# Weights split into high and low parts on TensorE and ScalarE instead of GpSimd

**Profiler page.** The page is one execution under the profiler, slowest core; times in us unless marked ns, Lnnn a source line. Parts: engine busy times, 40 slices in busy tenths (PEclk is TensorE's granted clock), DMA queues, the critical chain, the costliest instruction groups (busy, mean ns, idle before and its releaser), DMA issues.

```text
span 260.2 us, 3904 instructions
## 1 busy us (share of the span) xinstructions
PE 250.7 (96%) x1272; PEld 211.0 (81%) x1272; DVE 197.5 (76%) x472; ACT 178.7 (69%) x336; POOL 95.6 (37%) x138
## 2 busy tenths in 40 slices
PE   6898989999999999999999999999999999999994
PEld 5898866888888888888888888888888888887883
DVE  4999899899985989778986898598958784335222
ACT  2289287698758984888488857887589844866430
POOL 2368461977913190309230652147060006000000
PEclk9869599999999999999999999999999999999999
DMA  6999800060020002000100002000200020002002
GB/s 209 418 401 397 337 3 0 4 242 0 3 81 0 0 3 82 1 0 3 48 32 3 0 0 82 4 0 0 83 0 0 0 83 0 1 1 83 0 0 81
DMA packets 9332, 17.45 MB, mean 67 GB/s; under 512 B 864, under 2 KB 5088, under 8 KB 9184
## 3 DMA queue, kind: packets, MB, share of 16 engines
q1 hardware_dynamic: 8880, 16.78, 17.5%
q10 hardware_dynamic: 432, 0.43, 0.5%
HBM read 13.01 MB, written 4.19 MB: 66 GB/s over the span
## 4 chain that ended last, share of the span: by engine, by line
PE 86%; DVE 10%; DMA 1%; issue 1%; ACT 1%; POOL 0%; DVEq 0%; POOLq 0%
PE ps_h L1056 12%; PE ps_h L1058 11%; PE ps_ff L1056 11%; PE ps_h L1057 11%; PE ps_ff L1058 11%; PE ps_ff L1057 11%; PE ps_p L1056 3%; PE ps_p L1099 3%; PE ps_p L1058 3%; PE ps_p L1057 3%; PE ps_q L1148 2%; PE ps_q L1138 2%; DMA pk<-in_pk 1%; DVE stats_a L462 1%; DVE z L530 1%
## 5 line engine op out<-in xcount | busy, mean ns | idle before, releaser
L879 ACT ACTIVATE h<-ps_h,pk 128x512 f32<-128x512 f32 x64 | 44.4, 694 | 53.6 <-PE ps_h L1058 44.2
L609 DVE TENSOR_TENSOR hl<-h,hh 128x512 fp32r<-128x512 f32 x64 | 43.7, 689 | 28.1 <-ACT hh L880 27.3
L1056 PE MATMUL ps_h<-vh,w1l 128*128 128x512 f32 x128 | 51.9, 405 | 0.7 <-DVE vl L603 0.6
L1056 PE MATMUL ps_ff<-hh,w2l 128*128 128x512 f32 x128 | 51.2, 400 | 0.0
L1058 PE MATMUL ps_h<-vh,w1h 128*128 128x512 f32 x128 | 50.4, 394 | 0.0
L1058 PE MATMUL ps_ff<-hh,w2h 128*128 128x512 f32 x128 | 50.3, 393 | 0.0
L1057 PE MATMUL ps_h<-vl,w1h 128*128 128x512 f32 x128 | 50.2, 392 | 0.0
L1057 PE MATMUL ps_ff<-hl,w2h 128*128 128x512 f32 x128 | 49.9, 390 | 0.0
L880 ACT ACTIVATE hh<-ps_h,pk 128x512 fp32r<-128x512 f32 x64 | 44.1, 689 | 0.0
L1056 PEld LDWEIGHTS ps_h<-vh,w1l 128*128 128x128 f32 x128 | 24.1, 188 | 6.2 <-DVE vl L603 1.1
L1058 PEld LDWEIGHTS ps_ff<-hh,w2h 128*128 128x128 f32 x128 | 24.1, 188 | 5.6
(11 more groups left out here) (153 smaller groups left out, 467.0 us busy)
## 6 DMA issues: line engine op xcount, KB each, us to landing
y<-in_xt SPq DMA_DIRECT2D x8, 512.0 KB, 12.2
xs<-in_xr SPq DMA_DIRECT2D x7, 512.0 KB, 12.7
out_y<-y SPq DMA_DIRECT2D x14, 256.0 KB, 2.5
wall<-in_wall SPq DMA_DIRECT2D x1, 1280.0 KB, 10.4
w<-in_w SPq DMA_DIRECT2D x2, 512.0 KB, 9.1
h<-in_w SPq DMA_DIRECT2D x2, 512.0 KB, 12.6
wall<-in_wall SPq DMA_DIRECT2D x3, 256.0 KB, 5.7
xs<-in_xr SPq DMA_DIRECT2D x2, 256.0 KB, 3.9
```

The lines of the kernel that those rows point to most:

```text
L609: dve.tensor_tensor(hl[:, f % HS, :], h[:, f % HS, :], hh[:, f % HS, :].bitcast(F32), ALU.subtract)\
L879: act.activation(h[:, f % HS, :], ps_h[:, f % 2, :], ACT.Gelu_apprx_tanh, bias=vec(V_B1 + f))
L1056: pe.matmul(dst, wl, ah, start=start, stop=False)
```

**Timings so far.**

- median of 3 runs: 262.05 us (261.84 to 262.38)
- the profiled execution's own time: 262.02 us
- its span, first to last instruction: 260.2 us
- busy share of the span: TensorE, VectorE, ScalarE, GpSimd: 96%, 76%, 69%, 37%
- mean granted TensorE clock, share of full speed: 0.974
- granted clock from 10 to 20, 20 to 30, 30 to 35 us; 35 to 240: 0.66, 0.75, 0.82; 1.00
- VectorE busy, 10 to 20 and 20 to 30 us: 9.64 and 9.83 of 10
- ScalarE busy, 10 to 20 and 20 to 30 us: 7.53 and 5.61 of 10

**Reference program.**

```python
mod = t @ Wm + bm                      # 6 vectors of 256 per sequence
y_mod = _ln(y) * (1 + scale_a[:, None]) + shift_a[:, None]
# _s5: Lam_bar = exp(Lam * exp(log_step)); B_bar = ((Lam_bar - 1) / Lam)[:, None] * (B_re + 1j * B_im)
#      xs[t] = Lam_bar * xs[t - 1] + B_bar @ u[t];  2 * Re(xs @ C) + D_diag * u
a_y = _s5(y_mod, ...)
y = y + gate_a[:, None] * a_y
cond = t @ Wc + bc                     # scale_c, shift_c
y_norm = _ln(y) * (1 + scale_c[:, None]) + shift_c[:, None]
y_mod = y_norm * (1 + scale_ff[:, None]) + shift_ff[:, None]
h = jax.nn.gelu(y_mod @ W1 + b1)
return y + gate_ff[:, None] * (h @ W2 + b2)
```

**Modification.** TensorE makes the low parts of `w1` and `w2` in PSUM: the identity times the weight in fp32, plus the negated identity times the high part in fp32r. ScalarE copies each from PSUM into `w1l` or `w2l`. The low parts of B and C go from GpSimd to VectorE, and ten small constants (128x1) from VectorE to GpSimd. GpSimd makes the negated identity, in a slot of `hh`. The conversions of the last two chunks of `w1` go ahead of the first group's scan on ScalarE, four of thirteen fillers leave TensorE, and the orders of VectorE, ScalarE and TensorE are new, in the start-up and in the loop.

```diff
+        minus_ident = hh[:, 1, 0:P]
 # GpSimd
+            pool.tensor_scalar(minus_ident[:, :], ident[:, :], -1.0, None, ALU.mult).then_inc(pool_consts, 1)
             rstd_of_x(0)
-            pool.wait_ge(b_high, 1)
-            pool.tensor_tensor(btl[:, :, :], bt[:, :, :], bth[:, :, :].bitcast(F32), ALU.subtract).then_inc(b_low, 1)
-            rstd_of_x(1)
             pool.wait_ge(re_dt_made, 1)
             pool.tensor_tensor(sc[:, 4:5], e_base[:, :], sc[:, 3:4], ALU.pow).then_inc(mag_raised, 1)
-            low_w1(0)
+            rstd_of_x(1)
+            pool.wait_ge(inverse_made, 1)
+            pool.tensor_tensor(sc[:, 18:19], vec(V_LR), sc[:, 17:18], ALU.mult).then_inc(inv_r_made, 1)
...
+            pool.wait_ge(k_i_made, 1)
+            pool.tensor_scalar(sc[:, 29:30], sc[:, 27:28], -2.0, None, ALU.mult).then_inc(k_i2_made, 1)
             rstd_of_x(2)
             normalise_x(1, 0)
             normalise_x(1, 1)
-            pool.wait_ge(c_high, 1)
-            pool.tensor_tensor(ctl[:, :], ct[:, :], cth[:, :].bitcast(F32), ALU.subtract).then_inc(c_low, 1)
-            low_w1(1)
-            low_w2(0)
+            rstd_of_y1(0)
             make_modulation()
-            low_w2(1)
-            rstd_of_y1(0)
-            low_w2(2)
             rstd_of_y1(1)
-            low_w2(3)
...
-            low_w1(2)
-            low_w1(3)
...
 # VectorE, start-up
+            dve.wait_ge(b_high, 1)
+            dve.tensor_tensor(btl[:, :, :], bt[:, :, :], bth[:, :, :].bitcast(F32), ALU.subtract).then_inc(b_low, 1)
...
+            low_u(0, 0)
+            low_u(0, 1)
+            stats_of_x(1, 0)
...
+            stats_of_x(1, 1)
+            rotate_sin(0)
+            rotate_cos(0, 0)
+            make_drive(0)
+            rotate_sin(1)
+            scan(0)
...
+            dve.wait_ge(c_high, 1)
+            dve.tensor_tensor(ctl[:, :], ct[:, :], cth[:, :].bitcast(F32), ALU.subtract).then_inc(c_low, 1)
+            scan(1)
...
             rotate_cos(1, 0)
-            normalise_first_y1(0)
+            normalise_first_y1(1)
             stats_of_x(2, 0)
-            normalise_first_y1(1)
+            low_v(0, 0)
+            stats_of_x(2, 1)
+            low_v(0, 1)
             rotate_sin(2)
             rotate_cos(1, 1)
+            add_skip(1, 0)
             make_drive(2)
-            low_v(0, 0)
             scan(2)
-            low_v(0, 1)
...
 # ScalarE
+            def low_w(n):
+                act.wait_ge(w_summed, n + 1)
+                if n < N_CHUNK:
+                    act.activation(w1l[:, n].rearrange("p k c -> p (k c)"), ps_ff[:, n % 2, :], ACT.Copy).then_inc(w1_low, 1)
+                else:
+                    c = n - N_CHUNK
+                    act.activation(w2l[:, 2 * c:2 * c + 2].rearrange("p k c -> p (k c)"), ps_ff[:, n % 2, :], ACT.Copy)\
+                       .then_inc(w2_low, 1)
...
+            low_w(1)
+            high_w2(2)
             act.preload_act_table(ACT.Gelu_apprx_tanh)
+            low_w(2)
+            high_w2(3)
             high_u(1, 0)
-            high_w2(2)
             high_u(1, 1)
+            low_w(3)
             make_skip(1, 0)
-            high_w2(3)
             make_skip(1, 1)
+            low_w(4)
+            low_w(5)
+            make_v(0, 0)
             swap_drive(1, 0)
-            swap_drive(1, 1)
-            make_v(0, 0)
             high_v(0, 0)
             make_v(0, 1)
             high_v(0, 1)
-            high_w1(2)
-            swap_scanned(2)
+            swap_drive(1, 1)
+            low_w(6)
+            low_w(7)
             gelu(0, 0)
 # TensorE
+            def sum_low_w(n):
+
+                if n < N_CHUNK:
+                    pe.wait_ge(w1_high, n + 1)
+                    w, wh = w1[:, n], w1h[:, n]
+                else:
+                    c = n - N_CHUNK
+                    pe.wait_ge(w2_high, c + 1)
+                    w, wh = w2[:, 2 * c:2 * c + 2], w2h[:, 2 * c:2 * c + 2]
...
+                pe.matmul(ps_ff[:, n % 2, :], ident[:, :], w.rearrange("p k c -> p (k c)"), start=True, stop=False)
+                pe.matmul(ps_ff[:, n % 2, :], minus_ident[:, :], wh.rearrange("p k c -> p (k c)"), start=False, stop=True)\
+                  .then_inc(w_summed, 1)
...
             modulate_scale()
+            modulate_shift()
             turn_x(0, 0)
+            modulate_drive()
+            turn_x(0, 1)
+            keep_busy(3)
+            sum_low_w(0)
+            sum_drive(0, 0)
+            sum_drive(0, 1)
             modulate_gate()
-            modulate_shift()
-            turn_x(0, 1)
-            modulate_drive()
-            sum_drive(0, 0)
-            keep_busy(3)
-            sum_drive(0, 1)
+            modulate_rest(0)
             keep_busy(4)
...
             sum_states(0, 0)
             sum_states(0, 1)
+            modulate_rest(4)
             turn_x(1, 0)
             turn_y1(0, 0)
             turn_x(1, 1)
+            sum_low_w(3)
             turn_y1(0, 1)
+            sum_low_w(4)
+            sum_low_w(5)
+            turn_yn(0, 0)
+            sum_drive(1, 0)
             keep_busy(7)
-            sum_drive(1, 0)
             keep_busy(8)
+            turn_yn(0, 1)
             sum_drive(1, 1)
-            turn_yn(0, 0)
-            keep_busy(9)
-            turn_yn(0, 1)
-            keep_busy(10)
-            keep_busy(11)
-            keep_busy(12)
+            sum_low_w(6)
+            sum_low_w(7)
             f1(0, 0)
...
```

More of the change, by code:

```diff
@@ L155, in cond_seq_kernel @@
         mag_made = sem("mag_made")
+        inverse_made = sem("inverse_made")
+        inv_r_made = sem("inv_r_made")
+        inv_i_made = sem("inv_i_made")
+        inv_r_signed = sem("inv_r_signed")
+        inv_i_signed = sem("inv_i_signed")
+        lb_r_made = sem("lb_r_made")
+        lb_i_made = sem("lb_i_made")
+        k_a_made = sem("k_a_made")
+        k_b_made = sem("k_b_made")
+        k_r_made = sem("k_r_made")
+        k_i_made = sem("k_i_made")
+        k_r2_made = sem("k_r2_made")
         k_i2_made = sem("k_i2_made")
@@ L158, in cond_seq_kernel @@
         zeros_made = sem("zeros_made")
+        gate_made = sem("gate_made")
+        w_summed = sem("w_summed")
         turns_made = sem("turns_made")
@@ L410, in _ @@
             rstd_of_x(0)
-            pool.wait_ge(b_high, 1)
-            pool.tensor_tensor(btl[:, :, :], bt[:, :, :], bth[:, :, :].bitcast(F32), ALU.subtract).then_inc(b_low, 1)
-            rstd_of_x(1)
             pool.wait_ge(re_dt_made, 1)
             pool.tensor_tensor(sc[:, 4:5], e_base[:, :], sc[:, 3:4], ALU.pow).then_inc(mag_raised, 1)
-            low_w1(0)
+            rstd_of_x(1)
+            pool.wait_ge(inverse_made, 1)
+            pool.tensor_tensor(sc[:, 18:19], vec(V_LR), sc[:, 17:18], ALU.mult).then_inc(inv_r_made, 1)
+            pool.wait_ge(inverse_made, 1)
+            pool.tensor_tensor(sc[:, 19:20], vec(V_LI), sc[:, 17:18], ALU.mult).then_inc(inv_i_made, 1)
+            pool.wait_ge(inv_i_made, 1)
+            pool.tensor_tensor(sc[:, 21:22], sc[:, 19:20], sign[:, :], ALU.mult).then_inc(inv_i_signed, 1)
+            pool.wait_ge(inv_r_made, 1)
+            pool.tensor_tensor(sc[:, 20:21], sc[:, 18:19], sign[:, :], ALU.mult).then_inc(inv_r_signed, 1)
+            pool.wait_ge(lb_i_made, 1)
+            pool.wait_ge(inv_i_signed, 1)
+            pool.tensor_tensor(sc[:, 24:25], sc[:, 23:24], sc[:, 21:22], ALU.mult).then_inc(k_a_made, 1)
+            pool.wait_ge(lb_r_made, 1)
+            pool.wait_ge(k_a_made, 1)
+            pool.tensor_scalar(sc[:, 26:27], sc[:, 22:23], sc[:, 18:19], sc[:, 24:25], ALU.mult, ALU.add)\
+                .then_inc(k_r_made, 1)
+            pool.wait_ge(lb_r_made, 1)
+            pool.wait_ge(inv_i_made, 1)
+            pool.tensor_tensor(sc[:, 25:26], sc[:, 22:23], sc[:, 19:20], ALU.mult).then_inc(k_b_made, 1)
+            pool.wait_ge(k_r_made, 1)
+            pool.tensor_scalar(sc[:, 28:29], sc[:, 26:27], sign[:, :], 2.0, ALU.mult, ALU.mult).then_inc(k_r2_made, 1)
+            pool.wait_ge(lb_i_made, 1)
+            pool.wait_ge(k_b_made, 1)
+            pool.wait_ge(inv_r_signed, 1)
+            pool.tensor_scalar(sc[:, 27:28], sc[:, 23:24], sc[:, 20:21], sc[:, 25:26], ALU.mult, ALU.subtract)\
+                .then_inc(k_i_made, 1)
+            pool.wait_ge(k_i_made, 1)
+            pool.tensor_scalar(sc[:, 29:30], sc[:, 27:28], -2.0, None, ALU.mult).then_inc(k_i2_made, 1)
             rstd_of_x(2)
@@ L692, in _ @@
             step('turn_up', dve.tensor_scalar(c(6), c(5), INV_TWO_PI, ROUND_TO_256TH, ALU.mult, ALU.add))
[L693 to L696, removed]
+            after('dt')
+            dve.tensor_tensor(c(3), lr, c(2), ALU.mult).then_inc(re_dt_made, 1)
             after('turn_up')
@@ L701, in _ @@
             step('tf', dve.tensor_scalar(turn_f[:, :], steps[:, :], c(7), None, ALU.mult))
+            stats_of_x(0, 1)
+            normalise_first_x(0)
             after('turn')
@@ L704, in _ @@
                 op1=ALU.add))
```

(182 more changed lines are left out.)

49 lines of the change are left out of this document (18 added, 31 removed).

**Outcome.** Run time went down by 1.5%.

The kernel takes 257.94 us (median of four runs, 257.78 to 259.52) against 262.22 us for the kernel before in the same measurement: the ratio is 0.985 with a 95% interval of 0.980 to 0.989. That is 4.3 us less between the medians and 4.0 between the means. Executions more than 1.5% above the fastest of the same kernel are left out of the medians and ratios of the experiments. The profiled execution took 258.06 us, with a span of 256.3 us.

What follows compares the result with a forecast made beforehand. VectorE was taken to set the start of the feed-forward part, and gapless TensorE work the stretch from there to its last matmul. Terms of -2.7, -1.7, +2 and +0.5 gave about -1.9, so 260.1 us, range 257.6 to 262.3.

Steps and rivals of the forecast that it cites:

- The frame: Feed-forward part: TensorE works without a gap, so the end moves with its start; the reordered loop neither gives nor takes.
- The collisions: VectorE ahead of the feed-forward part: two ops and a cast slowed beside GpSimd's weight subtractions; removal gains about 2.7 us.
- The term for the order around v: VectorE: scan, product and sum go behind v's last low part, one statistic comes ahead; 1.7 us gained.
- The cost of the late drive sum: TensorE's low part and filler ahead of the first drive sum start the rotation about 2 us later.
- The +0.5 for ScalarE's new work ahead of v: Six of ScalarE's eight copies and two conversions stand ahead of v, costing perhaps 0.5 us.
- strongest counter-case: Identity products at low clock, ScalarE's queue the chain to v: feed-forward starts 1.5 us later, 263.5 us; slower given 0.15.

**Why the prediction was right in its direction and too small by half.**

The prediction was 260.1 us with a range of 257.6 to 262.3; the kernel took 257.94, a gain of 4.1 us on the 262.05 it was made from, where 1.9 was summed. The main cause is the collisions of GpSimd's two-input subtractions with VectorE's two-input ops: taking two of these subtractions away in the kernel before gave 2.3 us. The other 1.7 us or so aren't traced to one cause; they hang on TensorE's clock in the newly ordered start-up, which the identity sums (TensorE's products that make the low parts) keep high. That the time fell inside the range is partly luck: 1.7 us were counted as won and 2.5 as lost in terms that came out at 0 to 1 and at 0, so two errors nearly cancelled, and the clock wasn't in the sum.

- **The frame was right.** It said that the end moves with the start of the feed-forward part and that the loop neither gives nor takes. The start moved from 42.83 to 38.44 us, the last matmul from 255.61 to 251.67; the stretch between them grew by 0.45 us.

- **The collisions were right, 2.7 forecast, 2.3 measured.** With GpSimd busy on a 128x512 subtraction (1.47 us), a 128x256 product and a 128x256 difference on VectorE took 1.49 and 1.51 us; after the change both take about 0.42. With only these two subtractions taken off GpSimd in the kernel before, the two ops took 0.41 each and the kernel 259.71 us instead of 261.98. With the change's orders from v on, the same two subtractions again cost 2.3 us (261.95 against 259.61). The Trainium skill says in "SBUF — State Buffer", section "Who interferes with whom", that a VectorE instruction with two SBUF inputs contends with a GpSimd instruction that reads SBUF. The trace agrees for subtraction against VectorE (1.49 against 0.41 us).

- **The term for the order around v was wrong, 1.7 forecast, 0 to 1 us measured.** It took the scan, the rotation and the sum that went behind the low parts of v as time won. With that move alone on VectorE, beside the collisions taken away and some fillers, the feed-forward part did start at 38.85 us, but then stood 2.6 us for ScalarE, and the kernel took 263.63 us. With all the change's orders from v on and the old start-up, again without the collisions, the kernel took 259.61 us, as without these orders (259.71). Its one traced execution started the part at 38.93 us, 1.42 earlier than with the old orders, and took 258.65 us against 259.60, about 1 us less; the other three, at a lower granted clock (0.978 against 0.986), took 259.58 to 259.71. The step that failed was to price moved work by its duration without asking who needs it next.

- **The cost of the late drive sum was wrong, +2 forecast, 0 measured.** The first drive sum, with a low part and a filler now ahead of it, was to put the rotation off. The prediction priced one sum and one filler at 1.91 us each, the duration of a filler at half clock. TensorE ran at full clock, the filler took 1.17 and the sum 1.24 us, and the second transposition of x came 1.57 us earlier (10.02 instead of 11.59). The first drive sum started at 12.96 us, before at 13.21, and the first rotation at 15.96 against 16.18. The +0.5 for ScalarE's new work ahead of v did not show either, though no run isolates it: the last high part of v was ready at 37.43 us, before at 41.25.

- **What the sum had no term for was the clock.** Before, TensorE had half its clock from 11.30 to 18.12 and from 24.95 to 31.78 us; in the profiled execution after the change, nowhere. With the old orders the first of these stretches cost nothing: with seven more matmuls in the two gaps it disappeared, and the kernel took 261.93 us, as before. In the new start-up the clock matters: with the eight identity sums left out and everything else kept (ScalarE's copies too, and GpSimd making no low parts of weights), the mean granted clock fell to 0.96 to 0.97 and the kernel took 261.73 us, the gain lost. With fillers in the sums' place the time came back to 259.02 to 260.01, although GpSimd subtracted again. So for the time it is not a sum's product that counts but its load on TensorE. The change's own four executions point the same way: at a mean clock of 0.997 to 1.000 three took 257.78 to 258.06, and the one at 0.987 took 259.52. The prediction's strongest counter-case had the sums running at the low clock; they were what kept the clock high.

- **Open.** How the 1.7 us divide between the orders from v on, the new start-up orders and the clock isn't measured: no run had the new start-up orders with a high clock, no collisions and no sums. Nor was the second half-clock stretch of the kernel before taken out alone; the 2.3 us of the collisions contain it: with the two subtractions taken away, the granted clock was 1.00 there instead of 0.52.

**What to carry to other kernels.**

Before you put a two-input elementwise op on GpSimd, look at what VectorE does at that moment: two of eight such ops cost this kernel 2.3 us; the other six, in the trace of the kernel before, lengthened only small ops of VectorE, the worst a 128x1 product that took 0.54 us instead of 0.15. Price TensorE work in a start-up at the clock it will have then, and treat fillers as load-bearing: removing 9 us of TensorE's work ahead of the feed-forward part made the kernel 3.8 us slower. An earlier start of the bound stage is worth only what the stage's second input can follow; follow the next unit of work through every queue before booking it.

**What the runs showed of the hardware that was not expected.**

- Which engine loses a collision depended on GpSimd's op here. Beside its subtractions of 128x512 (two inputs) VectorE's ops took 1.49 and 1.51 us, and each ended 0.28 us after the subtraction did (24.92 and 26.35 against 24.64 and 26.07). Beside its normalisation (`tensor_scalar`, one large input; 19.53 to 25.02 us after the change) VectorE's two-input ops on 128x256 stayed at 0.41 to 0.50, and one on 128x512 took 0.93 instead of 0.68. The normalisation itself took 5.49 us for four of 128x256, and 3.96 before.

```profile
23.32 1.32 POOL L377 TENSOR_TENSOR w1l<-w,w1h 128x512 fp32r<-128x512 f32 x1
...
23.29 0.93 DVE L528 TENSOR_TENSOR y<-y,skip 128x512 f32<-128x512 f32 x1
...
25.22 0.68 DVE L528 TENSOR_TENSOR y<-y,skip 128x512 f32<-128x512 f32 x1
```

- The fp32 identity product of 128x512 takes 0.86 us at full clock (two instructions of 0.43 in the chain of waits), the fp32r one 0.24, a factor of 3.6. The Trainium skill, in "FP8 and Floating Point Precision", section "TensorE Precision Notes", gives true fp32 four passes through the array; the trace is near that.

```profile
28.54 0.86 PE ps_ff L1217 x2
29.40 0.24 PE ps_ff L1218
```

- Before the change the granted clock fell at 24.95 us, while TensorE was still shown busy with the last matmuls of the modulation; it went idle only at 25.28.

```profile
23.33 1.95 PE L1164 MATMUL ps_h<-pk,wall 128*128 128x16 f32 x16
...
24.80:25.00 0.20, 0.20 (x4) 0.20 (x3) 0.20 (x2) 0.20 (x1) 0.20 (x1) 0.87 1.11 420
```
